# Last block of a macaron transformer: per-batch norm and logits inside attention, three routing classes, scatter to slots and back

### What is the reference?

```python
def _L0_ffn_ref(hidden_states, gate_w, gate_up_proj, down_proj):
    x = hidden_states.reshape(-1, h)
    p = jax.nn.sigmoid(x @ gate_w.T)
    p = p / jnp.sum(p, axis=-1, keepdims=True)
    w, idx = jax.lax.top_k(p, 2)
    w = w / jnp.sum(w, axis=-1, keepdims=True)
    combine = jnp.sum(jax.nn.one_hot(idx, e) * w[..., None], axis=1)
    gate, up = jnp.split(jnp.einsum('th,ehf->etf', x, gate_up_proj), 2, axis=-1)
    y = jnp.einsum('eti,eih->eth', silu(gate) * up, down_proj)
    return jnp.einsum('eth,te->th', y, combine)

x = x + 0.5 * _L0_ffn_ref(_layernorm(x), gate_w, gate_up_proj, down_proj)
x = x + _L0_attn_ref(_layernorm(x), w_qkv, w_out)      # softmax(q k / 4, causal) v, then w_out
x = x + 0.5 * _L0_ffn_ref(_layernorm(x), gate_w, gate_up_proj, down_proj)
```

### What was edited?

The last mixture block is rewritten, and part of it moves into the attention pipeline.

- For each batch, once its attention output is in `x_sb`: mean and variance (`AGG`), the inverse root and the offset on GpSimd (`ROOT_L`), the normed rows on ScalarE (`XN`), four transposes (`XT`), their copy (`XC`), four small matmuls for the logits (`LOGIT`) and their copy (`LC`).
- Token tiles are routed in three classes of 16, 12 and 4 (`CUT`). The routing of the first class runs in pieces between VectorE's steps of batches 9 to 14, that of the second in one piece in the last batch, that of the third between the first expert tiles.
- The one-hot matmuls, the store to `normed` and the gathers are gone from this block. ScalarE writes each normed row twice, GpSimd puts a number behind each copy, and an indirect DMA scatters it to its slot in `grouped`; the expert tiles are loaded from there by plain DMAs, with 12 buffers. Each result is scattered by that number to the place of its token in `returned`, and plain DMAs of SyncE load it from there.
- Rows of `grouped` are 264 elements wide instead of 256, in both blocks. The down weights are loaded again, since their place holds tables of the routing during attention.
- The output is stored one token tile at a time instead of two.

The diff, cut to its core (the new entries of the four lists are those with `_L`, `X`, `LOGIT`, `LC`, `SIG`, `CC`, `AGG`, `COUNT`, `PASSED`, `ROUTE` and `SCATTER`; the other entries stay in their order, but `STATS` comes later in its list):

```diff
+    CUT = (0, 16, 28, NT)
+    CLASSES = len(CUT) - 1
+    WIDE = [CUT[a + 1] - CUT[a] for a in range(CLASSES)]
+    SHARED_T = NE_T - E
+    SURE_0 = (CUT[1] * P * TOPK - E * (P - 1)) // P
+    SURE_1 = (CUT[2] * P * TOPK - E * (P - 1) - E * P) // P // RING * RING
+    ORDER = list(range(SURE_1)) + list(range(SHARED_T, NE_T)) + list(range(SURE_1, SHARED_T))
+    DONE_0 = CUT[1] * TOPK + E
+    DONE_1 = CUT[2] * TOPK + E
...
+    W = H + 8
+    PLACES_X = 12
+    PLACES_Y = 16
+    DUMP = TOPK * WIDE[2] * P
+    ID_0 = [DUMP + (NE_T + TOPK * WIDE[1]) * P, DUMP + NE_T * P, 0]
...
+    grouped = nc.dram_tensor("grouped", [NE_T * P, W], F32).ap()
+    returned = nc.dram_tensor("returned", [(TOPK * NT + NE_T) * P, H], F32).ap()
...
+        PE_TURN = [(-1, SCORE, 3), (-2, PASSED, 0), (-2, T, 5), (-2, T, 6), (-1, SCORE, 4), (-2, PV, 0), (-1, SCORE, 5), (-3, XT, 0), (-2, T, 7),
+                   (-2, COUNT, 1), (-2, T, 8), (-1, SCORE, 6), (-2, T, 9), (-1, SCORE, 7), (-2, PV, 1), (-3, LOGIT, 0), (-2, T, 10), (-2, T, 11),
+                   (-1, SCORE, 8), (0, COUNT, 0), (-1, SCORE, 9), (-2, PV, 2), (0, V, 0), (-2, PV, 3), (-1, SCORE, 10), (1, NORM, 0),
                    (-1, SCORE, 11), (-2, UN, 0), (-2, UN, 1), (1, Q, 0), (-1, MAX, 0), (-2, TR, 0), (1, K, 0),
                    (-2, TR, 1), (-2, PR, 0), (-2, PR, 1), (0, SCORE, 0), (-1, T, 0), (0, SCORE, 1), (-1, T, 1),
                    (-1, T, 2), (-1, T, 3), (0, SCORE, 2), (-1, T, 4)]
+        ACT_TURN = [(12, MID_Q, 0), (12, HI_K, 0), (10, ROW_L, 0), (10, T, 0), (10, T, 1), (9, XN, 0), (10, T, 2), (10, T, 3), (10, ROW_L, 1), (10, T, 4),
+                    (10, T, 5), (10, T, 6), (9, XC, 0), (10, PV, 0), (10, T, 7), (10, T, 8), (10, ROW_L, 2), (10, PV, 1), (9, LC, 0), (10, T, 9), (10, T, 10),
+                    (10, T, 11), (10, PV, 2), (12, CC, 0), (12, MID_K, 0), (10, PV, 3), (9, SIG, 0), (12, V, 0), (13, NORM, 0), (10, ROW_L, 3), (11, MAX, 0),
+                    (13, HI_Q, 0), (10, TR, 0), (10, TR, 1), (10, ROW_L, 4)]
+        DVE_TURN = [(16, ROUTE, 0), (17, SCORE, 7), (20, MIX, 0), (17, SCORE, 8), (16, ROUTE, 1), (17, SCORE, 9), (18, LOW_K, 0), (20, MOMENTS, 0),
+                    (16, ROUTE, 2), (17, SCORE, 10), (16, ROUTE, 3), (17, SCORE, 11), (16, UN, 0), (17, MAX, 0), (16, UN, 1), (16, ROUTE, 4), (20, NORM, 0),
+                    (19, LEFT_Q, 0), (16, PR, 0), (16, PR, 1), (18, SCORE, 0), (16, STATS, 0), (18, SCORE, 1), (16, AGG, 0), (18, SCORE, 2),
+                    (16, ROUTE, 5), (18, SCORE, 3), (19, LEFT_K, 0), (16, ROUTE, 6), (18, SCORE, 4), (16, ROUTE, 7), (18, SCORE, 5), (19, LOW_Q, 0),
+                    (18, SCORE, 6)]
+        POOL_TURN = [(8, FETCH, 2), (4, SCATTER, 0), (3, MASK, 10), (3, MASK, 11), (8, FETCH, 3), (4, SCATTER, 1), (7, ROOT, 0), (3, ROOT_L, 0), (9, FETCH, 0),
+                     (4, SCATTER, 2), (4, MASK, 1), (4, MASK, 2), (4, SCATTER, 3), (4, MASK, 4), (4, MASK, 5), (9, FETCH, 1), (4, SCATTER, 4),
+                     (4, MASK, 7), (4, MASK, 8)]
...
+        def root_l(pool, b):
+            ts = slice(2 * b, 2 * b + 2)
+            pool.wait_ge(l["agg_ready"], b + 1)
+            nc.gpsimd.tensor_tensor(rstd[:, ts], var[:, ts], minus_half[:, 0:2], ALU.pow).then_inc(l["root_step"], 1)
+            pool.wait_ge(l["root_step"], b + 1)
+            nc.gpsimd.tensor_tensor(offset[:, ts], mean[:, ts], rstd[:, ts], ALU.mult).then_inc(l["root_ready"], 1)
...
+        def write_ids(t):
+            return nc.gpsimd.tensor_copy(row_places[t][:, :, H:H + 1].bitcast(U32), ids[:, t, :].unsqueeze(2)).then_inc(l["ids_ready"], 1)
+        def scatter(t, signal):
+            a = sum(t >= c for c in CUT[1:-1])
+            target = grouped[0:(NE_T - (0, SURE_0, SURE_1)[a]) * P, :]
+            for k in range(TOPK):
+                nc.gpsimd.indirect_dma_start(target, bass.IndirectOffsetOnAxis(slot[:, t, k:k + 1], 0), row_places[t][:, k, :], None)\
+                    .then_inc(signal, 16)
+        def scatter_first(pool):
+            t = scattered_first[0]
+            if t >= CUT[1]:
+                return
+            scattered_first[0] += 1
+            if t == 0:
+                pool.wait_ge(const_step, 7 + CLASSES)
+                pool.wait_ge(l["slots_ready"], 1)
+            pool.wait_ge(l["row_ready"], t + 1)
+            write_ids(t)
+            pool.wait_ge(l["ids_ready"], t + 1)
+            scatter(t, at[f"gathered{t % RING}"])
...
+                elif kind == XT:
+                    after(pe, l["xn_ready"], 2 * b + 2)
+                    after(pe, at["left_ready"], 2 * min(b + 4, B))
+                    for u in range(2):
+                        for c in range(HC):
+                            last = nc.tensor.transpose(bankA[:, c * S + u * P:c * S + (u + 1) * P],
+                                                       xn[:, u, c * P:(c + 1) * P], ident[:, :])
+                    last.then_inc(l["xn_transposed"], 1)
+                elif kind == LOGIT:
+                    after(pe, l["xnT_ready"], b + 1)
+                    for u in range(2):
+                        for c in range(HC):
+                            last = nc.tensor.matmul(bankA[:, u * E:(u + 1) * E], xnT_l[:, c * S + u * P:c * S + (u + 1) * P], gwT[:, c, 0:E],
+                                                    start=(c == 0), stop=(c == HC - 1))
+                    last.then_inc(l["logits_done"], 1)
...
+            nc.scalar.activation(row_places[t][:, :, 0:H], x_sb[:, t, :].unsqueeze(1).broadcast_to([P, TOPK, H]), ACT.Identity,
+                                 scale=rstd[:, t:t + 1], bias=offset[:, t:t + 1]).then_inc(l["row_ready"], 1)
+        ROWS_AT = {(B - 1, 0): 1, (B - 1, 1): 3, (B - 1, 2): 3, (B - 1, 3): 6, (B - 1, 4): 1}
...
+        def logistic(act, a):
+            act.wait_ge(l["logits_ready"], CUT[a + 1] // 2)
+            nc.scalar.preload_act_table(ACT.Sigmoid)
+            nc.scalar.activation(prob[:, CLASS[a], :], prob[:, CLASS[a], :], ACT.Sigmoid).then_inc(l["prob_ready"], 1)
...
+                if kind == XN:
+                    after(act, l["root_ready"], b + 1)
+                    after(act, l["xn_transposed"], b)
+                    for u in range(2):
+                        t = 2 * b + u
+                        nc.scalar.activation(xn[:, u, :], x_sb[:, t, :], ACT.Identity, scale=rstd[:, t:t + 1], bias=offset[:, t:t + 1])\
+                            .then_inc(l["xn_ready"], 1)
+                elif kind == XC:
+                    after(act, l["xn_transposed"], b + 1)
+                    after(act, l["logits_done"], b)
+                    nc.scalar.copy(xnT_l, bankA[:, :]).then_inc(l["xnT_ready"], 1)
+                elif kind == LC:
+                    after(act, l["logits_done"], b + 1)
+                    nc.scalar.copy(prob[:, 2 * b:2 * b + 2, :].rearrange("p t e -> p (t e)"), bankA[:, 0:2 * E]).then_inc(l["logits_ready"], 1)
+                elif kind == SIG:
+                    for a in range(CLASSES - 1):
+                        if 2 * b + 2 == CUT[a + 1]:
+                            logistic(act, a)
+                            nc.scalar.preload_act_table(ACT.Exp)
+                elif kind == CC:
+                    if b == COUNTED:
+                        act.wait_ge(l["counts_done"], 1)
+                        nc.scalar.copy(table[0].copied, bankA[:, :]).then_inc(l["counts_ready"], 1)
+                elif kind == ROW_L:
+                    make_rows(act, n, b)
...
+        def route(dve, a):
+            ts, wide, tb = CLASS[a], WIDE[a], table[a]
+            dve.wait_ge(l["prob_ready"], a + 1)
+            ranked = prob[:, ts, :]
+            for j in range(TOPK):
+                yield from chain(dve, nc.vector.tensor_reduce(top[j][:, ts], ranked, AX.X, ALU.max))
+                yield from chain(dve, nc.vector.tensor_tensor(tb.eq, ranked, over_e(top[j], ts), ALU.is_equal))
+                yield from chain(dve, nc.vector.tensor_tensor(tb.cand, tb.eq, rev[:, :].unsqueeze(1).broadcast_to([P, wide, E]), ALU.mult))
+                yield from chain(dve, nc.vector.tensor_reduce(first[:, ts], tb.cand, AX.X, ALU.max))
+                yield from chain(dve, nc.vector.tensor_tensor(tb.pick[j], tb.cand, over_e(first, ts), ALU.is_equal))
+                if j == 0:
+                    yield from chain(dve, nc.vector.scalar_tensor_tensor(out=tb.rest, in0=tb.pick[0], scalar=-2.0, in1=prob[:, ts, :],
+                                                                         op0=ALU.mult, op1=ALU.add))
+                    ranked = tb.rest
+            nc.vector.tensor_tensor(picks[:, ts, :], tb.pick[0], tb.pick[1], ALU.add).then_inc(l["picks_ready"], 1)
+            yield from chain(dve, nc.vector.tensor_tensor(wsum[:, ts], top[0][:, ts], top[1][:, ts], ALU.add))
+            yield from chain(dve, nc.vector.reciprocal(wrec[:, ts], wsum[:, ts]))
+            for j in range(TOPK):
+                nc.vector.scalar_tensor_tensor(out=weight[:, ts, j], in0=top[j][:, ts], scalar=0.5, in1=wrec[:, ts],
```

(190 more changed lines are left out.)

736 lines of the change are left out of this document (474 added, 262 removed).

### Where does the old version spend its time?

One profiled execution on the slowest core, in us unless ns is written; L12 is line 12 of the kernel. 1 busy time (PEld: TensorE's weight loads), 2 busy tenths in 40 slices (PEclk: granted clock), 3 DMA queues, 4 the chain that ended last, 5 costly groups with the idle time before them and its releaser, 6 DMA issues.

```text
span 863.7 us, 17915 instructions
## 1 busy us (share of the span) xinstructions
PE 664.0 (77%) x5486; PEld 534.8 (62%) x5503; DVE 520.5 (60%) x1407; ACT 403.2 (47%) x962; POOL 398.6 (46%) x466
## 2 busy tenths in 40 slices
PE   2549999888689999999999998674553999777300
PEld 2338888777467777777777776453342899666300
DVE  7887543334688888888888876378511334244333
ACT  2534666554255555555665664571112666443100
POOL 4133555654435545444454322403375564346274
PEclk9959999999899999999999999985665999888655
DMA  7873555555644434344433331051233557334453
GB/s 244 286 239 100 160 158 159 151 144 130 171 115 128 131 114 132 113 116 128 124 112 106 87 104 41 3 196 44 66 116 94 152 165 146 104 102 136 140 176 118
DMA packets 94160, 113.48 MB, mean 131 GB/s; under 512 B 11648, under 2 KB 84624, under 8 KB 94096
## 3 DMA queue, kind: packets, MB, share of 16 engines
q1 hardware_dynamic: 80240, 74.87, 27.4%
q0 software_dynamic: 13824, 37.77, 17.6%
q10 hardware_dynamic: 32, 0.02, 0.0%
HBM read 49.30 MB, written 33.55 MB: 96 GB/s over the span
## 4 chain that ended last, share of the span: by engine, by line
PE 65%; DVE 12%; issue 10%; ACT 4%; POOL 3%; DMA 2%; another core or an unknown queue 1%; DVEq 1%; SPq 1%; ACTq 0%; POOLq 0%
PE bank L872 17%; PE bank L879 9%; PE bank L474 6%; PE bank L415 5%; PE bank L460 5%; PE bank L435 5%; PE bank L863 4%; PE bank L422 3%; PE bank L494 3%; PE bank L438 3%; POOL shared L710 2%; PE bank L482 1%; PE bank L841 1%; DVE stats L1058 1%
## 5 line engine op out<-in xcount | busy, mean ns | idle before, releaser
L872 PE MATMUL bank<-xeT,shared 128*128 128x128 f32 x1280 | 182.1, 288 | 15.1 <-issue 7.9
L699 POOL DMA_INDIRECT spare<-normed,source x128 | 123.2, 963 | 139.7 <-PE bank L863 59.2
L872 PEld LDWEIGHTS bank<-xeT,shared 128*128 128x128 f32 x1280 | 167.0, 204 | 19.4 <-issue 19.2
L1138 DVE TENSOR_TENSOR hid<-bank,silu 128x128 f32<-128x128 f32 x160 | 46.7, 292 | 189.2 <-ACT silu L992 119.7
L365 POOL TENSOR_SCALAR_AFFINE_SELECT pr<-pr 128x512 f32<-128x512 f32 x128 | 81.2, 658 | 153.9 <-ACT pr L532 153.5
L879 PE MATMUL bank<-wd_sb,hid 128*128 x320 | 106.0, 415 | 50.7 <-issue 34.3
L589 DVE TENSOR_REDUCE mx<-bank 128x2 f32<-128x512 f32 (+1 forms) x192 | 128.0, 687 | 27.9 <-PE bank L438 22.2
L532 ACT ACTIVATE pr<-bank 128x512 f32<-128x512 f32 x192 | 102.8, 608 | 30.4 <-PE bank L460 18.0
L992 ACT ACTIVATE silu<-bank 128x128 f32<-128x128 f32 x160 | 44.7, 279 | 140.4 <-PE bank L872 89.6
L1002 ACT COPY shared<-wgu_sb 128x512 f32 x160 | 97.9, 613 | 24.9 <-DVE eid L1159 16.1
L710 POOL DMA_INDIRECT shared<-grouped_out,slot x64 | 62.8, 982 | 65.2 <-DVE x_sb L1312 25.4
(11 more groups left out here) (175 smaller groups left out, 1045.5 us busy)
## 6 DMA issues: line engine op xcount, KB each, us to landing
grouped_out<-shared SPq DMA_DIRECT2D x160, 128.0 KB
shared<-parts SPq DMA_DIRECT2D x154, 128.0 KB
spare<-parts SPq DMA_DIRECT2D x70, 128.0 KB
normed<-shared SPq DMA_DIRECT2D x16, 512.0 KB, 3.6
wgu_sb<-_L_ffn_gate_up_proj_dram SPq DMA_DIRECT2D x8, 512.0 KB, 8.8
out_dram<-x_sb SPq DMA_DIRECT2D x16, 256.0 KB
x_sb<-in_L_attn_x_dram SPq DMA_DIRECT2D x3, 1024.0 KB, 10.1
wd_sb<-in_L_ffn_down_proj_dram SPq DMA_DIRECT2D x4, 512.0 KB
```

The source lines that it names most:

```text
L699: nc.gpsimd.indirect_dma_start(xe[f][r], None, normed, bass.IndirectOffsetOnAxis(source[:, j:j + 1], 0)).then_inc(arrival(f, r), 16)
L872: last = nc.tensor.matmul(bank[2 + u][:, h * P:(h + 1) * P], wgu_tile[u][:, c, h * I:(h + 1) * I], xeT[:, u, c, :], start=(c == 0), stop=( ...
```

### What were the times without the change?

| | before |
|---|---|
| median of 3 runs | 865.83 us (864.58 to 869.18) |
| profiled execution: time, span | 865.48 us, 863.7 us |
| TensorE busy | 664.0 us (77%) |
| VectorE busy | 520.5 us (60%) |
| ScalarE busy | 403.2 us (47%) |
| GpSimd busy | 398.6 us (46%) |
| mean granted TensorE clock | 0.888 |

### What happened to the run time?

Run time went up by 2.9%.

The changed kernel takes 891.05 us (median of 9 runs, 887.33 to 893.25) against 865.83 us before (median of 10 runs). The ratio is 1.0291, 95% interval 1.0264 to 1.0317: slower by 2.9%, about 25 us.

What follows compares the result with a forecast made beforehand. TensorE paces attention; the last block is bound before and behind its expert tiles. Attention 559 plus 26 gives 585, logits to 593, tiles 135 plus 8 to 736, tail 29 to 765, queues to 768 us; range 742 to 812.

Steps and rivals of the forecast that it cites:

- TensorE sets the pace of attention, and the new transposes and logits cost 1.4 us a batch: In attention: TensorE busy 238.2 of 240 us; four transposes and four small matmuls with waits add 1.4 us, 22 us in all.
- VectorE has room for the first class's routing: In attention: VectorE's 36 us free in 240 take aggregates and first-class routing; the last batch's piece may cost a few microseconds.
- Attention ends at 585 us: End of attention: 26 us added, so it ends at 585 us instead of 559.
- The last block takes 180 us behind attention: Last mixture block: from attention's end at 585 us, through logits, expert tiles and tail, to 765 us.
- The tail: Behind the last expert tile: some 18 token tiles to combine at 1.6 us each, 29 us with the last store.
- The start of the expert tiles: Between attention and expert tiles: the last batch's logits take about 8 us, so tiles start at 593 us.
- The tiles: Last block: 80 expert tiles at 1.69 us take 135 us, plus 8 us of waits on scatters and combines.
- The strongest way to the other side: In attention: batches stall 7 us each, 105 us in all, and scatters pace expert tiles; about 875 us; slower given 0.03.

### Why was the prediction wrong?

**The main cause.** The change puts into each batch's turn a chain that begins with the sum just made (projection added to `x_sb`, statistics, inverse root, normed rows), and places its steps on GpSimd and ScalarE ahead of masks and exps of the next batch that are ready to run. Both engines take their lists in order, so they stop until the root and offset are there, 3.5 us after the projection is added, and TensorE stops with them, for about 2.5 us in each batch, and is granted less clock (0.93 instead of 1.00 within 300 to 400 us). A batch takes 25.6 us in the steady part instead of 20.0. With the same operations but the chain's steps further down all three lists the batch takes 21.6 us and the kernel 829.72 us against 858.65 of the kernel before on the same chip (ratio 0.9626, 3.7% less); as it was written the change is 2.9% slower. With the lists as the change has them, but root and normed rows working on the batch before, whose statistics are long made, the batch takes 22.1 us and the kernel 838.34 us (ratio 0.9751): the wait costs, not the work.

**TensorE sets the pace of attention, and the new transposes and logits cost 1.4 us a batch.** This is the step that failed. As a size of the added load it was nearly right: with the chain moved down a batch takes 21.6 us, 1.6 more, and that is what the four transposes (0.59 us) and the logits (1.00 us) take on TensorE. But the sum took the load for the whole price. I had written "with their waits" and given the waits nothing, where a batch became 5.6 us longer: I compared busy times (TensorE 238.2 of 240 us, VectorE 203.9, ScalarE 139.8, GpSimd 115.9) and never placed the new steps into a timeline of one turn. From the first projection's end to the root it would have been two VectorE sums, two statistics and the aggregates between two maxima, and one GpSimd operation of 0.7 us; and the masks that follow in GpSimd's list feed the first PV product, which in the kernel before began 3.7 us behind the projection (473.0 against 469.3 us in one batch). The free time of GpSimd (52%) was no help, since it lay in the wrong place: it waited 91.1 of 200 us at the masks for the exps before them, and after the change 73.3 us at the root with masks behind it. Of the 100.8 us by which batches 2 to 15 became longer, the waits that moving the chain took away, with the lower clock behind them, are 53.8 us (376.5 less 322.7), the added load is about 22 us (1.6 times 14), and some 25 us are left, nearly all in batches 9 to 15.

**VectorE has room for the first class's routing.** I gave this a few microseconds, and the sigmoid and the scatters of that class, which also run inside attention, nothing. The 25 us that stay with the chain moved down have more than one source, as the timeline of that kernel shows; some 15 of them lie in batches 13 to 15. (Batches are counted from 0 and marked by ScalarE's copy of their negated maxima.) The sigmoid is one source: ScalarE loads one activation table, uses it and loads the other back, and TensorE waits for the two copies behind them.

```profile
433.12 1.28 ACT L726 ACT_TABLE_LOAD   x1
...
434.41 0.42 ACT L727 ACTIVATE prob<-prob 128x256 f32<-128x256 f32 x1
...
434.85 1.28 ACT L749 ACT_TABLE_LOAD   x1
...
436.14 0.59 ACT L772 COPY v_sb<-bank 128x512 f32<-128x512 f32 x1
...
436.62 0.59 ACT L759 COPY anT<-bank 128x512 f32<-128x512 f32 x1
437.27 3.48 PE L606 MATMUL bank<-anT,wqk 128*128 128x256 f32 x8 [2.53 <-ACT anT L759]
```

This batch, batch 9, took 25.9 us, 4.3 more than those before it: 2.5 us of stop, and then eight matmuls in 3.48 us that take 1.73 at full clock. The routing operations on VectorE are another: from 450.4 to 463 us the chain of waits of the same kernel runs on VectorE, with no more than 0.3 us between two operations, maxima, routing and the first block's sums in turns. VectorE was busy 85% before, and each routing operation stands ahead of a maximum that TensorE waits for. The price is small at first: the batch of these rows, batch 10, took 22.2 us, 0.6 more than the steady ones; batch 11, with more routing and the counts, took 24.7.

```profile
450.40 0.69 DVE mx L1008
451.09 0.60 DVE parts L1003
451.69 0.60 DVE mx L1008
452.29 0.33 DVE top L813
452.62 0.60 DVE mx L1008
```

These two are read from the trace; no run took the sigmoid or the routing out. In batch 13 it is also GpSimd's scatters ahead of the masks: with these behind the masks that batch fell from 26.3 to 23.6 us, while the next two rose to 32 us, since ScalarE then had to wait for a row's place to come free. What holds batches 14 and 15 was not taken apart. In the kernel as the change has it, the last batch, in which VectorE does the second class's routing in one piece, ends 32 us after its copy of the maxima instead of 18; no run separates that either.

**Attention ends at 585 us.** It ended at 674. This step alone misses by 89 us of the 123 by which the time missed: 101 us were lost in batches 2 to 15 and 14 behind the last copy, where 26 were forecast for both.

**The last block takes 180 us behind attention.** It took 215, against 305 before: the direction and most of the size were right. The tail was right (29 us forecast, 25 measured: the plain loads keep up with the sums). The start of the expert tiles was forecast 8 us behind attention and came after 15. The tiles were mis-sized: I took 1.69 us for all 80 and 8 us for stops, 143 us; the first 13 took 52 us and the other 67 took 123 (1.84 each), 175 us in all. In the first 13 ScalarE stands still for 8.8 us at the second tile and for 5 to 6 us at two later places, while GpSimd issues indirect DMAs back to back for most of that time. Loading only a quarter of the down weights did not take that away (829.57 us against 829.72 with the chain moved down in both, the longest stop 8.0 us instead of 8.8). What holds ScalarE there stays open, and so does why the other tiles took 1.84 us.

**The strongest way to the other side** was the right one in kind: each batch waiting in turn on ScalarE's copies and VectorE's routing for 7 us, about 875 us. The batch became 5.6 us longer in the steady part and 7.2 us over all. That 7.2 meets the 7 is in part luck: the steady waits were those for the inverse root, on GpSimd, which that sentence did not name, and on ScalarE at the normed rows. With only ScalarE's and TensorE's steps moved down and GpSimd still waiting, a batch took 25.1 us and the kernel 870.96, 1.3% more than the kernel before on that chip. I gave this way a chance of 3%, although the lists in the diff and one batch of the timeline were enough to test it.

In "Perfetto Trace Analysis" (Optimization Strategy) the Trainium skill says that where the most contended engine changes over time, performance may be improved by interleaving the regimes. The runs bear it out under one condition: with the interleaved chain placed where its data is ready the kernel is 3.7% faster than the one before, placed where it is not, 2.9% slower.

### What carries over to other kernels?

When work is put into a software pipeline of fixed in-order lists, do not add up busy times: take one turn from the timeline, mark when each new step's input is ready, and look at what stands behind the step in its engine's list. A new step belongs behind everything that is ready before it, on every engine that the chain crosses; here moving it on ScalarE and TensorE but not on GpSimd left the batch at 25.1 of 25.6 us. A cheap test is to let the step work on older data in the same place: if the time falls, it was the wait and not the work.

### What did the runs show of the hardware that I had not expected?

- Short stops also cost clock. Within 300 to 400 us the changed kernel's TensorE was granted 0.93 of full speed, with a stop of about 2.5 us in each batch; with the chain moved down it was granted 1.00. Behind the stop that ended at 483.63 us the granted clock was mostly the lower level (1.2 GHz), 0.55 in the mean from 483.6 to 487.0 us, and a group of 16 matmuls of one kind took 1.51 us there and 0.86 us once the clock was back at 2.4 GHz:

```profile
485.29 1.51 PE L665 MATMUL bank<-pr,v_sb 128*32 128x256 f32 x16
...
489.22 0.86 PE L665 MATMUL bank<-pr,v_sb 128*32 128x256 f32 x16
```

- By an estimate from these figures the lower clock costs 1.8 us of a batch (0.07 of 25.6 us); with the stop of 2.5 us that is about the 4.0 us between 25.6 and 21.6. Per instruction TensorE's busy time was 114 ns (90.84 us for 796) against 109 ns (99.15 us for 910). So the busy share, 91%, hides part of the loss: TensorE did 12.5% fewer instructions, not 8% less.
- Indirect DMAs issued back to back by GpSimd follow each other at 1.27 us, of which 0.96 us are busy, for scatters to memory as for the gathers of the tail before:

```profile
690.14 0.97 POOL L460 DMA_INDIRECT grouped<-v_sb,slot  x1 [0.15 <-issue]
...
691.42 0.96 POOL L460 DMA_INDIRECT grouped<-v_sb,slot  x1 [0.30 <-issue]
...
692.69 0.96 POOL L460 DMA_INDIRECT grouped<-v_sb,slot  x1 [0.30 <-issue]
...
705.38 0.28 ACT L1262 ACTIVATE act_rows<-bank 128x128 f32<-128x128 f32 x1 [8.83 <-remote]
```

- The last line is the stop of ScalarE at the second expert tile of the changed kernel, whose input from TensorE was done at 697.8 us. It came back in the runs with the chain moved down, 8.8 us with the whole weights loaded again and 8.0 us with a quarter of them, and no run found its cause.
